# Three more experts as fp16 halves, with the small GpSimd work moved

## What was changed

Experts 10, 12 and 14 become split experts too. ScalarE writes the high half of such an expert's weights (128x1536) into the place of expert 1, 2 or 3, in its loop at experts 6, 7 and 9; VectorE writes the low half at experts 6, 8 and 10. Their hidden activations also get a high half (ScalarE) and a low half (GpSimd). GpSimd computes the low halves of keys and values at experts 4 and 5, before both at expert 6. The one-row biases (1x512) are loaded early, scaled and turned to fp16 by ScalarE ahead of the first expert, and GpSimd subtracts once, right after its last power of the first norm. Groups of experts' scores now have one scale, and the factor of the split experts is in the constant `pick`.

```diff
+LATE_SPLITS = (10, 12, 14)
+LATE_HIGH = {6: 0, 7: 1, 9: 2}
+LATE_LOW = {6: 0, 8: 1, 10: 2}
...
+            sp.dma_start(rows[:, :], a["rows"]).then_inc(in_rows, 16)
...
-            sp.dma_start(rows[:, :], a["rows"]).then_inc(in_late, 16)
...
 def gate_up(e):
                 if split(e):
-                    pe.wait_ge(w_lo, e - FIRST_SPLIT + 1)
+                    if e in LATE_SPLITS:
+                        pe.wait_ge(late_lo, LATE_SPLITS.index(e) + 1)
+                    else:
+                        pe.wait_ge(w_lo, e - FIRST_SPLIT + 1)
...
 scalar, ahead of the first expert:
+            act.wait_ge(in_rows, 16)
+            act.activation(rows64[:, :], rows[:, :], ACT.Copy, scale=WS)
+            act.activation(rows16[:, 0], rows[:, :], ACT.Copy, scale=WS).then_inc(rows_hi, 1)
             act.wait_ge(ln_out, 1)
...
+            def late_high(i):
+                e = LATE_SPLITS[i]
+                act.wait_ge(in_w[e], 16)
+                act.wait_ge(acc_mm, home(e) + 1)
+                act.activation(slots[:, home(e), :].bitcast(F16)[:, 0:WE], slots[:, e, :], ACT.Copy, scale=WS).then_inc(late_hi, 1)
...
                 if split(e - 2):
                     highs(e - 2)
+                if e in LATE_HIGH:
+                    late_high(LATE_HIGH[e])
                 for i in range(NCHUNK):
                     if FIRST_CHUNK + i * (NE - 1 - FIRST_CHUNK) // NCHUNK == e:
                         chunk(i)
...
 gpsimd:
             power(1, 1)
+            pool.wait_ge(rows_hi, 1)
+            pool.tensor_tensor(rows16[:, 1], rows64[:, :], rows16[:, 0], ALU.subtract).then_inc(rows_ready, 1)
             for e in range(NE + 1):
...
-                if e == KEYS_AT:
+                if e == 4:
                     pool.wait_ge(kv_ready, 1)
                     pool.tensor_tensor(k16[:, 1], kT[:, :, :], k16[:, 0], ALU.subtract).then_inc(k_lo, 1)
+                if e == 5:
                     pool.wait_ge(vhi_ready, 1)
                     pool.tensor_tensor(vcols[:, 1, :, :, 0:HD], ...)
...
-            pool.wait_ge(in_late, 32)
-            link("pool", pool, pool.tensor_scalar(rows64[:, :], rows[:, :], WS, None, ALU.mult))
-            link("pool", pool, pool.tensor_copy(rows16[:, 0], rows64[:, :]))
-            pool.tensor_tensor(rows16[:, 1], rows64[:, :], rows16[:, 0], ALU.subtract).then_inc(rows_ready, 1)
...
 vector:
+            def late_low(i):
+                e = LATE_SPLITS[i]
+                w = slots[:, home(e), :].bitcast(F16)
+                dve.wait_ge(late_hi, i + 1)
+                dve.scalar_tensor_tensor(w[:, WE:2 * WE], slots[:, e, :], WS, w[:, 0:WE], ALU.mult, ALU.subtract).then_inc(late_lo, 1)
...
                     scored(3)
                     scored(4)
+                if e in LATE_LOW:
+                    late_low(LATE_LOW[e])
                 if e in (KEYS_AT + 2, KEYS_AT + 4):
```

More of the change, by code:

```diff
@@ L44 @@
 RAW_AT = 11
+LATE_SPLITS = (10, 12, 14)
+SPLITS = tuple(range(FIRST_SPLIT, FIRST_SPLIT + NSPLIT)) + LATE_SPLITS
+LATE_HIGH = {6: 0, 7: 1, 9: 2}
+LATE_LOW = {6: 0, 8: 1, 10: 2}
 GROUP = 3
@@ L156, in chip_program @@
         g, u, t, h = ([sb(f"{n}{i}", [P, KT, TC]) for i in range(RING - 1)] + [spare] for n, spare in zip("guth", (xT, res0, x2, sq)))
-        hh = sb("hh", [P, NSPLIT, 2, KT, TC], F16)
+        hh = sb("hh", [P, NSPLIT + len(LATE_SPLITS), 2, KT, TC], F16)
         rstdb = mean0
@@ L218, in chip_program @@
         w_scaled, w_lo, xhi_ready, xlo_ready = sem("w_scaled"), sem("w_lo"), sem("xhi_ready"), sem("xlo_ready")
+        late_hi, late_lo = sem("late_hi"), sem("late_lo")
         logit_mm, rdiff_ready, rexp_ready, sc_ready, scT_mm, scT_ready, sc16_ready, scB_mm, scB_ready = (sem(n) for n in (
@@ L240, in chip_program @@
             "xf_hi", "xf_lo", "gate_sum", "gate_ready", "x3b_ready", "fin_ready"))
-        rows_ready, xmean_ready = sem("rows_ready"), sem("xmean_ready")
+        rows_ready, xmean_ready, in_rows, rows_hi = sem("rows_ready"), sem("xmean_ready"), sem("in_rows"), sem("rows_hi")
         steps = {n: [sem(f"{n}_step"), 0] for n in ("dve", "pool")}
@@ L251, in split, with split_index, home @@
         def split(e):
-            return FIRST_SPLIT <= e < FIRST_SPLIT + NSPLIT
+            return FIRST_SPLIT <= e < FIRST_SPLIT + NSPLIT or e in LATE_SPLITS
+        def split_index(e):
+            return NSPLIT + LATE_SPLITS.index(e) if e in LATE_SPLITS else e - FIRST_SPLIT
+        def home(e):
+            return LATE_SPLITS.index(e) + 1 if e in LATE_SPLITS else e
         def split_stage(i):
@@ L263, in w16 @@
             c = part_ * WE + (KT * 2 * D + kt * D + m * P if which == 2 else kt * 2 * D + which * D + m * P)
-            return slots[:, e, :].bitcast(F16)[:, c:c + P]
+            return slots[:, home(e), :].bitcast(F16)[:, c:c + P]
         def chain(name, part_, kt, m, width=D):
@@ L308, in _ @@
             sp.dma_start(wkv[:, :], a["wkv"]).then_inc(in_kv, 16)
+            sp.dma_start(rows[:, :], a["rows"]).then_inc(in_rows, 16)
             def expert(e):
-                into = split_stage(e - FIRST_SPLIT) if split(e) else slots[:, e, :]
+                into = split_stage(e - FIRST_SPLIT) if split(e) and e not in LATE_SPLITS else slots[:, e, :]
                 sp.dma_start(into, a["experts"][e]).then_inc(in_w[e], 16)
@@ L496, in down @@
                 if split(e):
-                    pe.wait_ge(hlo_done, e - FIRST_SPLIT + 1)
+                    pe.wait_ge(hlo_done, split_index(e) + 1)
                 else:
@@ L505, in down @@
                             for wp, hp in ((0, 0), (0, 1), (1, 0)):
-                                mm = pe.matmul(o, w16(e, wp, 2, kt, m), hh[:, e - FIRST_SPLIT, hp, kt, :], start=False, stop=False)
+                                mm = pe.matmul(o, w16(e, wp, 2, kt, m), hh[:, split_index(e), hp, kt, :], start=False, stop=False)
                     else:
@@ L847, in highs @@
                 act.wait_ge(h_done, e + 1)
-                act.activation(hh[:, e - FIRST_SPLIT, 0], h[e % RING][:, :, :], ACT.Copy).then_inc(hhi_done, 1)
+                act.activation(hh[:, split_index(e), 0], h[e % RING][:, :, :], ACT.Copy).then_inc(hhi_done, 1)
             def scores_in():
@@ L865, in scores_spread @@
                 act.activation(scB[:, first:first + n, :], pairs(bank[7 - i % 2][:, 0:n * TC], n), ACT.Copy,
-                               scale=(1 / WS if split(first) else WS) / SS).then_inc(scB_ready, 1)
+                               scale=WS / SS).then_inc(scB_ready, 1)
             def chunk(i):
@@ L979, in _ @@
             link("pool", pool, pool.tensor_scalar(ub1[:, :, :], gub[:, :, 2:4], 1.0, None, ALU.add))
-            pool.tensor_scalar(ub1[:, early_experts, :], gub[:, early_experts, 2:4], 1.0, WS, ALU.add, ALU.mult).then_inc(const_ready, 1)
+            pool.tensor_scalar(ub1[:, early_experts, :], gub[:, early_experts, 2:4], 1.0, WS, ALU.add, ALU.mult)
+            late_experts = slice(LATE_SPLITS[0], LATE_SPLITS[-1] + 1, 2)
+            pool.tensor_scalar(ub1[:, late_experts, :], gub[:, late_experts, 2:4], 1.0, WS, ALU.add, ALU.mult).then_inc(const_ready, 1)
             gammas = const("in_gamma", "pn_beta").rearrange("p (v k) -> p v k", k=KT)
@@ L1001, in _ @@
             power(1, 1)
+            pool.wait_ge(rows_hi, 1)
+            pool.tensor_tensor(rows16[:, 1], rows64[:, :], rows16[:, 0], ALU.subtract).then_inc(rows_ready, 1)
             for e in range(NE + 1):
                 if split(e - 2):
-                    pool.wait_ge(hhi_done, e - 1 - FIRST_SPLIT)
-                    pool.tensor_tensor(hh[:, e - 2 - FIRST_SPLIT, 1], h[(e - 2) % RING][:, :, :], hh[:, e - 2 - FIRST_SPLIT, 0], ALU.subtract).then_inc(hlo_done, 1)
-                if e == KEYS_AT:
+                    pool.wait_ge(hhi_done, split_index(e - 2) + 1)
+                    pool.tensor_tensor(hh[:, split_index(e - 2), 1], h[(e - 2) % RING][:, :, :], hh[:, split_index(e - 2), 0], ALU.subtract).then_inc(hlo_done, 1)
+                if e == 4:
                     pool.wait_ge(kv_ready, 1)
                     pool.tensor_tensor(k16[:, 1], kT[:, :, :], k16[:, 0], ALU.subtract).then_inc(k_lo, 1)
+                if e == 5:
                     pool.wait_ge(vhi_ready, 1)
@@ L1385, in _ @@
             dve.wait_ge(x3b_ready, 1)
-            dve.wait_ge(in_late, 32)
+            dve.wait_ge(in_late, 16)
             link("dve", dve, dve.scalar_tensor_tensor(cgam[:, :], xo[:, :], tmean[:, 1, 0:1], late[:, 0, :], ALU.subtract, ALU.mult))
@@ L1429, in by_half @@
             "headrows": (i[:, None] == np.arange(D)[None, :] // HD).astype(f),
-            "pick": ((i[:, None] % 32 == e[None, :]) & (i[:, None] < 64)).astype(f),
+            "pick": ((i[:, None] % 32 == e[None, :]) & (i[:, None] < 64)).astype(f) * np.array([WS ** -2 if n in SPLITS else 1.0 for n in e], f),
             "rbias": spread(I["L0_ffn_router_bias"]), "rw": tiles(np.concatenate([I["L0_ffn_router_weight"].T[order], np.full((D, 1), 1 / D, f)], 1)).reshape(P, -1),
```

## The program it belongs to

```python
x = x + sparse_graph_attention(ctx_512, layernorm(x))      # top-k mask per row
# mixture of 16 experts, 4 of them chosen per token; every expert is computed
logits = x @ router_weight.T + router_bias                 # x: layernorm of the residual
router_scores = softmax of the top 4 logits, 0 elsewhere
gate_up = jnp.einsum('th,ehd->etd', x, gate_up_proj) + gate_up_proj_bias[:, None, :]
gate = jnp.minimum(gate_up[..., ::2], 7.0)
up = jnp.clip(gate_up[..., 1::2], -7.0, 7.0)
glu = gate * jax.nn.sigmoid(gate * 1.702)
out = jnp.einsum('etd,edh->eth', (up + 1.0) * glu, down_proj) + down_proj_bias[:, None, :]
out = (out * router_scores.T[:, :, None]).sum(axis=0)
x = x + out
x = x + cross_attention(layernorm(x), ctx_512)             # 16 heads of 16
x = x + chain_ffn(layernorm(x))                            # 4 steps on the last token, then a gate and a norm
```

## Baseline

| what | value |
|---|---|
| time, median of 3 runs | 120.58 us (120.56, 120.58, 121.34) |
| span of the profiled execution (its own time is one of the three above, not listed apart) | 118.8 us on core 2, the slowest |
| spans of the cores | 115.7 to 118.8 us |
| granted TensorE clock of core 2 | 1.00 to 90 us, 0.81 from 90 to 94 us, 0.50 after |
| busy | PE 104.6, DVE 86.9, ACT 63.3, POOL 31.5 us |

### Profiler output for the unedited kernel

How to read it: one execution, slowest core, us unless ns; L and a number is a source line. 1 busy time by engine, 2 the same in 40 slices (tenths; PEclk the granted TensorE clock), 3 DMA queues, 4 the chain that set the end, 5 groups by cost and what they waited for, 6 DMA issues and landing times.

```text
span 118.8 us, 2996 instructions; the slowest of 8 cores (115.7 to 118.8 us)
## 1 busy us (share of the span) xinstructions
PE 104.6 (88%) x1140; PEld 84.5 (71%) x1140; DVE 86.9 (73%) x317; ACT 63.3 (53%) x150; POOL 31.5 (27%) x50
## 2 busy tenths in 40 slices
PE   6799999976997999999999999999796999769910
PEld 1477753675987999998999998863374899556700
DVE  0189999254975945899999971778999988867361
ACT  4211838990998566886577781114889822111100
POOL 4120687796000224990000000200001101114210
PEclk9999999999999999999999999999999555555555
DMA  3889999999999999872857000000000000000001
GB/s 101 105 243 323 325 285 332 329 352 354 333 328 328 350 332 314 305 178 66 220 169 177 19 0 0 6 0 0 0 0 6 3 6 0 6 0 6 0 0 44
DMA packets 5135, 17.65 MB, mean 149 GB/s; under 512 B 705, under 2 KB 1089, under 8 KB 5122
## 3 DMA queue, kind: packets, MB, share of 16 engines
q1 hardware_dynamic: 5122, 17.47, 47.7%
HBM read 17.34 MB, written 0.13 MB: 147 GB/s over the span
## 4 chain that ended last, share of the span: by engine, by line
PE 56%; DVE 18%; POOL 9%; issue 9%; ACT 4%; POOLq 1%; DVEq 0%
PE bank L491 14%; PE bank L509 8%; POOL slots L965 5%; PE bank L345 4%; DVE mx L1330 4%; PE bank L488 4%; PE bank L623 3%; DVE chain L1165 2%; PE bank L734 2%; PE bank L741 2%; PE bank L395 2%; PE bank L400 2%; PE bank L636 2%; DVE slots L1172 1%; PE bank L682 1%
## 5 line engine op out<-in xcount | busy, mean ns | idle before, releaser
L491 PE MATMUL bank<-xn,slots 128*128 128x129 f32 x192 | 23.7, 276 | 0.5 <-DVE xn L1096 0.3
L491 PEld LDWEIGHTS bank<-xn,slots 128*128 128x128 f32 x192 | 22.4, 191 | 0.8 <-issue 0.8
L345 PE MATMUL bank<-ones 128*128 128x512 f16 x30 | 11.3, 525 | 1.2 <-POOL mhalf L948 1.2
L509 PE MATMUL bank<-h,slots 128*128 128x129 f32 x88 | 11.4, 276 | 0.0
L509 PEld LDWEIGHTS bank<-h,slots 128*128 128x128 f32 x88 | 10.5, 191 | 0.0
L835 ACT ACTIVATE g<-bank,gb 128x129 f32<-128x129 f32 x24 | 7.4, 360 | 5.4 <-PE bank L491 5.4
L1165 DVE SCALAR_TENSOR_TENSOR chain<-stage,chain 128x512 f16<-128x512 f32 x13 | 9.4, 749 | 0.6 <-ACT chain L872 0.6
L965 POOL TENSOR_TENSOR slots<-slots 128x1536 f16<-128x1536 f32 x3 | 9.3, 3103 | 1.6 <-ACT slots L788 1.6
L1022 POOL TENSOR_TENSOR crstd<-cvar,mhalf 128x1 f32<-128x1 f32 x5 | 2.7, 547 | 25.7 <-DVE cvar L1267 25.7
L1145 DVE TENSOR_SCALAR u<-bank,ub 128x129 f32<-128x129 f32 x24 | 7.2, 343 | 3.0 <-PE bank L491 3.0
L872 ACT ACTIVATE chain<-stage 128x512 f16<-128x512 f32 x13 | 7.8, 619 | 2.7 <-DMA stage<-in_chain 2.7
(11 more groups left out here) (292 smaller groups left out, 229.2 us busy)
## 6 DMA issues: line engine op xcount, KB each, us to landing
slots<-in_experts SPq DMA_DIRECT2D x16, 768.0 KB, 18.7
stage<-in_chain SPq DMA_DIRECT2D x13, 256.0 KB, 3.7
pack<-in_pack SPq DMA_DIRECT2D x1, 605.0 KB, 8.4
late<-in_late SPq DMA_DIRECT2D x1, 256.0 KB
ctx<-in_ctx SPq DMA_DIRECT2D x1, 192.5 KB, 2.4
xT<-in_xT SPq DMA_DIRECT2D x1, 129.0 KB, 2.4
wkv<-in_wkv SPq DMA_DIRECT2D x1, 128.0 KB, 3.5
out_x<-slots SPq DMA_DIRECT2D x1, 128.0 KB, 1.7
```

The costliest lines, as they stand in the source:

```text
L345: pe.matmul(b[:, :], ones16[:, :], ones16[:, :].unsqueeze(1).broadcast_to([P, 4, P]), start=True, stop=True)
L491: mm = pe.matmul(o, w32(e, which, kt, m), x[:, kt, :], start=(kt == 0), stop=(kt == KT - 1))
L509: mm = pe.matmul(o, w32(e, 2, kt, m), h[e % RING][:, kt, :], start=False, stop=(last and m == kt == KT - 1))
```

## On the chip

The kernel now needs 4.4% more time.

| | before | after |
|---|---|---|
| time, median | 120.60 us (120.56 to 121.34, 4 executions) | 126.41 us (125.31, 126.37, 126.45, 126.54) |
| ratio | | 1.0445, 95% interval 1.0397 to 1.0492: slower |
| profiled execution: slowest core | 118.8 us (core 2) | 123.5 us (core 3); this execution's time is 125.31 us |
| expert sum read by VectorE ("x2"), core 3 | 72.54 us | 77.25 us |
| last VectorE instruction, core 3 | 115.63 us | 120.22 us |

From here on, cores of the same kind are compared: core 3, and others whose first norm comes out near 29.4 us before and 29.9 after. The core that the page of before shows (core 2) had a hole of 0.60 us on TensorE at 37.6 us that cores 3, 4 and 5 did not have; it read x2 at 73.09 us and they at 72.54.

A forecast was written before the change was run, and what follows sets the result against it. VectorE was to replace TensorE as the expert stage's limit: about +2.5 us on VectorE put the stage's end at 73.9 instead of 73.05 us, plus possible small later costs. Forecast 121.5 us, range 119.6 to 122.7.

The forecast's parts named there:

- The first low half waits for ScalarE: Expert stage, VectorE: the low half runs from 47.35 to 49.0 us, so expert 7's clamps start 2.9 us late.
- A low half was put at 1.65 us: Expert stage, VectorE: each of three low halves of 1536 columns takes about 1.65 us, 5 us in all.
- TensorE's saving shows as idle time: Expert stage: VectorE becomes the limit, so what comes off TensorE turns into idle time there.
- VectorE's last product ends near 73.0 us: End of VectorE's expert work: last product, done at 70.5 us before, ends about 2.5 us later.
- the sum on VectorE: Expert stage: +5.0 low halves, +1.3 wait, -3.4 refund, +0.8 later chunks, less 1.2 idle time: about +2.5 us.
- 1.2 us as idle time filled: Expert stage, VectorE: 1.2 us of the added work fits into time in which VectorE stood idle.
- Only expert 15's down product follows: End of the expert stage: one 0.9 us down product after VectorE's last product, stage end 73.9 instead of 73.05 us.
- The subtraction beside the first norm: First norm: GpSimd's subtraction beside the norm's scaling may cost 0.1 to 0.3 us more.
- a refund of 3.4 us: Experts 7 and 8: VectorE gets 3.4 us back, as GpSimd's keys, values and rows no longer run beside it.
- Later work falls further behind the clock's drop: After the expert stage: later work falls further behind the clock's drop at about 93 us; no size given.
- The base: Kernel before the change: expert stage ends at 73.05 us, VectorE's last product is done at 70.5 us.
- the 1.9 forecast: Expert stage, TensorE: split products save about 0.6 us an expert, 1.9 us for three.

The follow-up runs named there:

- the moves alone: The change with only the moved GpSimd work and the bias rows on ScalarE, experts 10, 12 and 14 staying float32: 121.71 us, ratio 1.0088 against the kernel before.

## Review

### Why the prediction was wrong

Forecast: 121.5 us, between 119.6 and 122.7. Measured: 126.41 us. The direction of the central value was right, and its size about six times too small (0.9 us forecast, 5.8 measured).

**The main cause.** VectorE, already full in the expert stage, got three low halves of 128x1536 (1.75 us each, 5.3 us in all) into a queue that also paces TensorE, and each engine's fixed order turned further small steps into waits. With the low halves cut to two columns, and all waits and matmuls kept (those of the low halves then read the high ones), the kernel took 123.70 us in place of 126.41, and VectorE's instruction that reads the expert sum came 3.0 us sooner. TensorE's work shrank (102.9 us busy, 104.6 before), and it waited for VectorE. The forecast had this cause with nearly its full price; it failed in the steps that turn it into time, marked wrong below. On like cores (72.54 us before, 77.25 after) the expert sum is 4.7 us late in the profiled execution, which is its whole loss; 1.1 us more came in the other three executions.

Point by point:

- *The first low half waits for ScalarE, and expert 7's clamps start at 49.0 us in place of 46.1, 2.9 us late.* The wait was right; that the start came out at 49.04 us is luck. On the core compared here they started at 45.58 us before, so they are 3.5 us late. The forecast's core stood 0.55 us later than this one before the change, and the first norm, 0.5 us late after it, makes up for that. A low half was put at 1.65 us and took 1.75. Expert 11's clamps start 3.3 us late (62.51 us, before 59.26).
- *TensorE's saving shows as idle time.* Right: TensorE waits 1.65 and 1.15 us for clamps at 56.9 and 63.3 us. With the low halves at two columns, ScalarE's chunks ahead of the new high halves, expert 15's down product first and the bias subtraction put back, all at once, the saving appears: the kernel took 120.15 us, and the expert sum is read at 71.44 us, where the kernel before has 72.54.
- *VectorE's last product ends near 73.0 us.* Wrong, 74.48. The step that failed is the sum on VectorE: it took out 1.2 us as idle time filled, and had no term for the new high halves of hidden activations on ScalarE. The 1.2 us were not there to take: on the forecast's core VectorE is idle for 0.65 us between those clamps and its last product, and the 1.24 us ahead of the clamps are in the wait already. On like cores that idle time grew instead, from 0.4 to 1.3 us, and the stretch from the clamps to the end of the last product took 25.4 us, before 24.2, forecast 24.0. ScalarE stands still for VectorE's product of experts 10 and 12, the chunk that VectorE needs next comes behind it, and VectorE stands idle for 0.67 us twice. With ScalarE's chunks put ahead of those high halves the kernel took 124.98 us, 1.4 less.
- *Only expert 15's down product follows, so the stage ends 0.9 us after the last product.* Wrong, 2.8 us. Expert 14 is now a split expert: its activations pass ScalarE and GpSimd (74.18 to 75.34 us) before TensorE may start, and two down products come after. With expert 15's down product put first the kernel took 125.59 us, 0.8 less, and the expert sum was read 0.8 us sooner.
- *The subtraction beside the first norm costs 0.1 to 0.3 us.* Wrong, and the most surprising: 1.7 us. With that one instruction put back behind the experts the kernel took 124.71 us. It held a 0.23 us step of VectorE for 1.12 us, TensorE started 0.5 us late, and behind the longer wait the granted clock fell to 0.50 on some cores for about 3 us (seen in the profiled executions of three of the four other variants that keep the subtraction; 16 matmuls of expert 1 took 3.58 us in place of 2.02). The profiled execution of the change itself has no such fall between 30 and 34 us and took 125.31 us; the other three took 126.4 to 126.5, with slowest cores of 124.6 to 124.7 us in place of 123.5. That the fall is what they have more is inferred, since those three have no trace: their slowest cores stand 1.3 to 1.5 us above others of the same execution (124.6 or 124.7 us against 123.1 to 123.3), and with the moves alone, where the fall is seen, the two cores with it stand at 119.6 and 119.5 us and the three without it at 118.1 to 118.4.
- *GpSimd's keys, values and rows off VectorE are a refund of 3.4 us.* Right in size: from expert 7's clamps to the last product VectorE's busy time rose by 0.3 us (23.81 to 24.10) with two low halves of 1.75 us in it, so about 3.2 us came back. By itself the relief is worth nothing: with the moves alone the kernel took 121.71 us, 0.9% slower than before, as TensorE was the limit there.
- *Later work falls further behind the clock's drop near 93 us.* Wrong in the profiled execution: the drop moved with the work, to about 98 us. From the reading of the expert sum to VectorE's last instruction core 3 took 43.1 us before and 43.0 after.
- The base was also off by half a microsecond. The core from whose trace the forecast was worked out had a hole of 0.60 us on TensorE at 37.6 us that its neighbours had not, so its 73.09 us hid part of what the change adds at the start.

On the collision, the Trainium skill, page "SBUF — State Buffer", section "Who interferes with whom", says that a VectorE instruction with two inputs in SBUF contends with a GpSimd instruction that reads SBUF, and that the ports the two engines share are an exclusive lock. The trace agrees: GpSimd's 1x512 step starts at 28.64 us and ends at 29.79, and VectorE's 128x16 one, started 0.06 us behind it, ends at 29.82.

TensorE's saving comes to 1.1 us even with all four costs gone, and not to the 1.9 forecast. VectorE's two waits of 1.6 us for ScalarE near 46 and 49 us are not the reason: expert 10's gate-and-up product starts at 52.20 us there and at 52.22 before the change. Behind that TensorE is busy for 1.5 us less and idle for 0.4 us more, mostly in a wait of 0.58 us for GpSimd's low half of expert 12's activations. What stays open is the other 0.4 us of busy time, and why the clock falls on some cores and not on others.

### What to carry to other kernels

When work moves from the limiting engine to one that is nearly full, sum the second engine's queue instruction by instruction, and for each new instruction on a third engine ask which older instruction stands behind it in that engine's order, and who waits for that. Look at the last item of a pipeline by itself: a multi-engine hand-over that is hidden in the middle is bare at the end. A tiny instruction on GpSimd beside a short critical VectorE step can hold that step until it ends (here 0.9 us for a 1.15 us instruction), and the longer wait of TensorE went with a lower clock on some cores; put such work where nobody waits.

### What the runs showed of the hardware that was not expected

- A 1x512 subtraction on GpSimd (1.15 us, one partition) stretched a 128x16 VectorE instruction with two SBUF inputs from 0.23 to 1.12 us. Expert 6's score beside GpSimd's values took 1.34 us; a score alone takes 0.42. Not every overlap costs: in the kernel before, a 128x258 product of VectorE with two SBUF inputs took 0.41 us within a 1x512 cast of GpSimd (50.79 to 51.70 us on core 3).
- Behind a wait of TensorE that had grown by 0.5 us the granted clock fell from 1.00 to 0.50 on some cores of an execution and not on others with the same timeline (cores 2 and 4, not 3, 6 and 7, of the variant with the moves alone). With the bias subtraction put back it fell on none of the 8 profiled cores. On core 0 of the change the clock was at 0.50 from 26 to 29 us, ahead of that wait, and at 1.00 when the experts began; its expert sum was read at 77.21 us, like its neighbours'.
- Some cores read the expert sum 0.9 to 2.6 us before the others, in all variants, and are ahead from the start of the kernel on. Their first four matmuls of 257 columns took 0.70 us together and those of the others 1.23 us, with a granted clock of 1.00 in the records of both. In the profiled executions they are never the slowest, so they do not set the time.
